# Products in fp32 in place of sums of fp16 halves, in a decoder layer

### What is the reference?

```python
# time mixing
R = _time_interp(x, EPS_R) @ Wr.T + br          # K and V likewise, with their own weights
e = jnp.exp(jnp.clip(W + K, -20.0, 10.0))
past_attention = jnp.cumsum(e * V, axis=1)
past_energy = jnp.cumsum(e, axis=1)
WKV = (shift(past_attention) + eu * V) / (shift(past_energy) + eu)
out = (jax.nn.sigmoid(R) * WKV).reshape(n, t, -1) @ Wo.T + bo
x = layernorm(x + out)
# cross-attention
q = layernorm(x) @ Wq + bq
k = layernorm(ctx) @ Wk + bk
v = layernorm(ctx) @ Wv + bv
attn = softmax(q @ k.T * E ** -0.5)
x = layernorm(x + (attn @ v) @ Wo + bo)
# feed-forward: quantise, w1, depthwise convolution, silu, quantise, w2
x = layernorm(x + ffn(x))
```

### What was edited?

The time-mixing products K, V and R, the query products, the scores and the weighted values each become one fp32 product per pair of operand tiles. The high and low halves and what makes them on ScalarE, VectorE and GpSimd are gone. The factor 1024 of the sums lies in the interpolated inputs alone. The keys are transposed in fp32, four tiles per bank pair and copy; values are copied once from PSUM. The row peaks still use fp16 copies (q16, keys16). The loads of the three large weight matrices stand behind those for the context. Per pair of tiles the scores have two products in place of five, one of 128 rows and one of 65 (64 channels and the shift).

```diff
-            for i, n in enumerate(("WrT", "WkT", "WvT")):
-                load(w32[:, i], a[n].rearrange("(k p) n -> p k n", p=P), "d_wrkv")
...
+            for i, n in enumerate(("WrT", "WkT", "WvT")):
+                load(wrkv[:, i], a[n].rearrange("(k p) n -> p k n", p=P), "d_wrkv")
             load(wo, a["WoT"].rearrange("(k p) n -> p k n", p=P), "d_wo")
...
-            for i in range(3):
-                eng.wait_ge(S["d_wrkv"], 48)
-                eng.activation(wrkv[0][:, i], w32[:, i], ACT.Copy, scale=WS).then_inc(S["w_hi"], 1)
...
+            for g in range(KG):
+                cs = slice(4 * g * P, min(4 * (g + 1), KT) * P)
+                eng.wait_ge(S["kt_ps"], 2 * g + 1)
+                eng.activation(keysT[:, 0, cs], ps[:, KEY_BANKS[g % 2][0], 0:cs.stop - cs.start], ACT.Copy).then_inc(S["kt_act"], 1)
             for k in range(0, KT, 2):
-                eng.wait_ge(S["kt_ps"], k + 1)
-                eng.activation(keysT[:, :, k * P:(k + 1) * P],
-                               ps16(6 + k % 2)[:, 0:4 * P].rearrange("p (b n) -> p b n", b=4), ACT.Copy).then_inc(S["kt_even"], 1)
-            for k in range(KT):
-                eng.wait_ge(S["v_sum"], k + 1)
-                eng.activation(vals[:, 0, k, 0:C], vrow[:, k % 2], ACT.Copy).then_inc(S["v_hi"], 1)
+                eng.wait_ge(S["v_ps"], k + 1)
+                eng.activation(vals[:, k, 0:C], ps[:, V_BANKS[k % 4], 0:C], ACT.Copy, scale=1 / WS).then_inc(S["v_even"], 1)
...
+                if u in (NU - 5, NU - 4):
+                    b = u - (NU - 5)
+                    h = DB if b else P
+                    eng.wait_ge(S["r_ps"], CT * (NCH - 1))
+                    eng.activation(keys16[0:h, b], keysT[0:h, b], ACT.Copy).then_inc(S["keys16_done"], 1)
...
                     eng.wait_ge(S["s_ps"], n + 1)
                     if n >= 3:
-                        eng.wait_ge(S["p_lo"], n - 2)
+                        eng.wait_ge(S["pv_ps"], n - 2)
                     eng.activation(p32[:, s], ps[:, SCORE_BANK + n % 2], ACT.Exp, bias=ln64, scale=1 / PS).then_inc(S["p_out"], 1)
-                    eng.wait_ge(S["p_out"], n + 1)
-                    if n >= 3:
-                        eng.wait_ge(S["pv_ps"], n - 2)
-                    eng.activation(p16[0][:, s], p32[:, s], ACT.Copy).then_inc(S["p_hi"], 1)
...
-            def weight_low(i):
-
-                raw, parts = w32[:, i], [w[:, i] for w in wrkv]
-                eng.wait_ge(S["w_hi"], i + 1)
-                stt(parts[1], raw, WS, parts[0], ALU.mult, ALU.subtract).then_inc(S["w_ready"], 1)
...
-                mm(dst, parts[0], wvw[:, 0, 0], True, False)
-                mm(dst, parts[1], wvw[:, 0, 0], False, False)
-                mm(dst, parts[0], wvw[:, 1, 0], False, False)
-                mm(dst, parts[2], wvw[:, 0, 1], False, False)
-                mm(dst, parts[3], wvw[:, 1, 1], False, True).then_inc(S["v_ps"], 1)
+                mm(dst, keysT[:, 0, cs], v32[:, 0], True, False)
+                mm(dst, keysT[0:DB + 1, 1, cs], v32[0:DB + 1, 1], False, True).then_inc(S["v_ps"], 1)
...
                 for k in range(KC):
-                    for hw, hx in ((0, 0), (0, 1), (1, 0)):
-                        last = mm(ps[:, bank], wrkv[hw][:, i, k, cs], xi[hx][:, j % 2, i, k], n == 0, n == 5)
-                        n += 1
+                    last = mm(ps[:, bank], wrkv[:, i, k, cs], xi[:, j % 2, i, k], k == 0, k == KC - 1)
...
                         for k in range(KC):
-                            for hw, hx in ((0, 0), (0, 1), (1, 0)):
-                                last = mm(ps[:, bank], qkw[:, hw, k, i * P:(i + 1) * P], zT[:, hx, k], m == 0, m == 5)
-                                m += 1
+                            last = mm(ps[0:h, bank], qkw[:, k, i * P:i * P + h], zT[:, k], k == 0, k == KC - 1)
...
-                for m, (kb, qb) in enumerate(((0, 0), (1, 0), (0, 1), (2, 2), (3, 3))):
-                    last = mm(ps[0:w, SCORE_BANK + n % 2], keysT[:, kb, k * P:k * P + w], qT[:, b, qb], m == 0, m == 4)
+                dst = ps[0:w, SCORE_BANK + n % 2]
+                mm(dst, keysT[:, 0, k * P:k * P + w], qT[:, b, 0], True, False)
+                last = mm(dst, keysT[0:DB + 1, 1, k * P:k * P + w], qT[0:DB + 1, b, 1], False, True)
...
-                    for m, (hp, hv) in enumerate(((0, 0), (0, 1), (1, 0))):
-                        last = mm(ps[:, t, 0:C + 1], p16[hp][0:w, s, q], vals[0:w, hv, k], k == 0 and m == 0,
-                                  k == KT - 1 and m == 2)
+                    last = mm(ps[:, t, 0:C + 1], p32[0:w, s, q], vals[0:w, k], k == 0, k == KT - 1)
```

More of the change, by code:

```diff
@@ L37 @@
 NX = NCH * KT
+KG = -(-KT // 4)
 DB = D2 - P
@@ L104 @@
 K_BANK = 0
+KEY_BANKS = ((6, 7), (0, 4))
+V_BANKS = (1, 2, 3, 5)
 def v_bank(u):
@@ L121, in decoder_layer @@
         xres = sb("xres", [P, NT, C])
-        keysT = sb("keysT", [P, 4, KT * P], F16)
-        vals = sb("vals", [P, 2, KT, C + 1], F16)
-        qkw = sb("qkw", [P, 2, KC, 256], F16)
+        keysT = sb("keysT", [P, 2, KT * P])
+        vals = sb("vals", [P, KT, C + 1])
+        qkw = sb("qkw", [P, KC, 256])
         cvec = sb("cvec", [P, C])
@@ L153, in take @@
             return v if dt == F32 else v.bitcast(dt)
-        wrkv = [take(3 * KC * HC, F16).rearrange("p (i k n) -> p i k n", i=3, k=KC) for _ in range(2)]
+        wrkv = take(3 * KC * HC).rearrange("p (i k n) -> p i k n", i=3, k=KC)
         wo = take(CT * C).rearrange("p (k n) -> p k n", k=CT)
@@ L159, in decoder_layer @@
         xi0 = at[0]
-        xi_all = take(2 * 2 * 3 * KC * CH, F16)
-        xi = [xi_all.rearrange("p (h b i k n) -> p h b i k n", h=2, b=2, i=3, k=KC)[:, h] for h in range(2)]
+        xi = take(2 * 3 * KC * CH).rearrange("p (b i k n) -> p b i k n", b=2, i=3, k=KC)
         xtt0 = at[0]
         xtt = take(2 * KC * CH)
-        xtmp, xsum = (xtt.rearrange("p (w k n) -> p w k n", w=2, k=KC)[:, w] for w in range(2))
-        xint = [xsum, w1q[:, :, :].rearrange("p k n -> p (k n)").bitcast(F32).rearrange("p (k n) -> p k n", k=KC)]
+        xtmp = xtt.rearrange("p (w k n) -> p w k n", w=2, k=KC)
         decw = take(HC, F16)
@@ L191, in decoder_layer @@
         wvo32 = take(2 * C).rearrange("p (k n) -> p k n", k=2)
-        m232 = take(2 * C).rearrange("p (k n) -> p k n", k=2)
         v32 = take(2 * C).rearrange("p (k n) -> p k n", k=2)
[L195 to L199, removed]
         at[0] = XB = 8192
-        zh = take(2 * TPC * C, F16).rearrange("p (h t n) -> p h t n", h=2, t=TPC)
+        z = take(TPC * C).rearrange("p (t n) -> p t n", t=TPC)
         at[0] = xi0
-        qT = take(2 * 4 * CH, F16).rearrange("p (b k n) -> p b k n", b=2, k=4)
-        q64 = take(2 * CH).rearrange("p (k n) -> p k n", k=2)
+        keys16 = take(2 * KT * P, F16).rearrange("p (b n) -> p b n", b=2)
+        assert at[0] <= xi0 + 3 * KC * CH
+        q16 = take(2 * CH, F16).rearrange("p (k n) -> p k n", k=2)
+        qT = take(2 * 2 * CH).rearrange("p (b k n) -> p b k n", b=2, k=2)
         p32 = take(3 * CH).rearrange("p (s n) -> p s n", s=3)
-        p16 = [take(3 * CH, F16).rearrange("p (s n) -> p s n", s=3) for _ in range(2)]
         assert at[0] <= xtt0
         at[0] = xtt0
-        zT = take(2 * KC * CH, F16).rearrange("p (h k n) -> p h k n", h=2, k=KC)
+        zT = take(KC * CH).rearrange("p (k n) -> p k n", k=KC)
         cprod = take(C)
@@ L253, in decoder_layer @@
                      "idents ones ctx_zero ramp_made td_zero xt_zero x_plus_bo "
[L254 to L257, removed]
+                     "dec_ready colprep "
+                     "ctx_var ctx_seed ctx_normed keys_one vals_one kt_ps kt_act kt_dve keys16_done "
+                     "kq_ps kq_ready m2_ps wvo_copied vb_ps vb_ready xw_ready v_ps v_even v_odd "
+                     "xi_u xi_s "
                      "k_ps kw_ps v_mm r_ps eu_out e_out er_out eu_clip e_clip "
@@ L311, in _ @@
             load_xt(1)
-            eng.wait_ge(S["kblk_ready"], 2)
+            eng.wait_ge(S["kt_ps"], 2 * KG)
             for j in range(NCH):
@@ L350, in _ @@
                      allow_small_or_imprecise_dtypes=True).then_inc(S["ramp_made"], 1)
-            for i in range(3):
[L352 to L366, removed]
+            eng.memset(keysT[:, 1, :], XS).then_inc(S["keys_one"], 1)
+            eng.memset(vals[:, :, C:C + 1], XS).then_inc(S["vals_one"], 1)
             def clip(tile, sem):
@@ L395, in _ @@
                     clip_eu(u + 1)
-                if u < CT * (NCH - 1) and 2 <= c < 5:
-                    interpolate_low(j + 1, c - 2)
                 if u < NU:
@@ L459, in interpolate @@
                     eng.wait_ge(S[f"d_xt{b}"], 16 * (j // 2 + 1))
[L460 to L469, removed]
+                if n >= 2:
+                    eng.wait_ge(S["xi_s"], n - 1)
@@ L471, in _ @@
+                eng.activation(xtmp[:, n % 2], xtc[:, b, :, 2:CH + 2], ACT.Copy, scale=PS * (1.0 - EPS_RKV[i])).then_inc(S["xi_u"], 1)
             for i in range(3):
```

(147 more changed lines are left out.)

86 lines of the change are left out of this document (24 added, 62 removed).

### Where does the old version spend its time?

The page is one execution under the profiler, slowest core; times in us unless marked ns, Lnnn a source line. Parts: engine busy times, 40 slices in busy tenths (PEclk is TensorE's granted clock), DMA queues, the critical chain, the costliest instruction groups (busy, mean ns, idle before and its releaser), DMA issues.

```text
span 629.2 us, 7574 instructions
## 1 busy us (share of the span) xinstructions
PE 461.8 (73%) x2579; PEld 276.3 (44%) x2579; DVE 488.7 (78%) x948; ACT 332.9 (53%) x481; POOL 293.8 (47%) x270
## 2 busy tenths in 40 slices
PE   0265798999899899986989989978978927320770
PEld 0253444555445445553546556545534613110650
DVE  5676588997998999988784754876398566999894
ACT  2523466556546546552645736634455647964454
POOL 4311378887858858550323342668322210028510
PEclk9996899999999999988899989989898977955685
DMA  8705000000010000030000000000000000000003
GB/s 292 253 1 168 0 2 0 2 0 1 1 34 2 0 2 0 2 133 1 2 1 1 2 0 1 2 1 1 1 1 1 2 2 0 0 0 0 2 6 128
DMA packets 13290, 16.39 MB, mean 26 GB/s; under 512 B 1728, under 2 KB 11073, under 8 KB 13252
## 3 DMA queue, kind: packets, MB, share of 16 engines
q1 hardware_dynamic: 13252, 15.90, 7.6%
HBM read 13.81 MB, written 2.10 MB: 25 GB/s over the span
## 4 chain that ended last, share of the span: by engine, by line
DVE 42%; PE 32%; ACT 10%; issue 8%; POOL 7%; DMA 1%; ACTq 0%; DVEq 0%; POOLq 0%
PE ps L1190 30%; DVE reg L700 11%; DVE reg L1134 3%; DVE reg L887 3%; DVE stats L706 3%; POOL reg L401 2%; DVE xres L700 2%; DVE reg L1114 2%; DVE reg L696 2%; DVE xres L697 2%; POOL reg L335 2%; DVE reg L697 2%; ACT reg L469 2%; ACT xres L680 1%; ACT reg L560 1%
## 5 line engine op out<-in xcount | busy, mean ns | idle before, releaser
L1190 PE MATMUL ps<-reg 128*128 128x512 f16 (+2 forms) x892 | 203.9, 387 | 25.9 <-ACT reg L567 8.7
L1190 PEld LDWEIGHTS ps<-reg 128*128 128x128 f16 (+2 forms) x892 | 113.8, 130 | 113.8 <-ACT reg L567 13.8
L427 POOL TENSOR_TENSOR reg<-reg 128x512 f16<-128x512 f32 x52 | 62.3, 1199 | 138.3 <-ACT reg L594 136.9
L1190 PE MATMUL ps<-vals,reg 128*128 128x257 f16 (+1 forms) x624 | 79.6, 278 | 0.3 <-POOL reg L427 0.3
L1190 PE MATMUL ps<-reg,keysT 128*128 128x512 f16 (+1 forms) x260 | 68.9, 400 | 0.8 <-ACT reg L519 0.8
L590 ACT ACTIVATE reg<-ps,reg 128x512 f32<-128x512 f32 x52 | 35.6, 685 | 62.3 <-PE ps L1190 62.2
L1190 PEld LDWEIGHTS ps<-vals,reg 128*128 128x128 f16 (+1 forms) x624 | 60.4, 99 | 18.4 <-issue 1.3
L441 POOL TENSOR_TENSOR reg<-reg 128x512 f32<-128x512 f32 x17 | 29.9, 1793 | 63.4 <-ACT reg L638 63.4
L887 DVE TENSOR_REDUCE reg<-ps 128x1 f32<-128x512 f32 x64 | 33.9, 567 | 28.9 <-PE ps L1190 28.7
L700 DVE SCALAR_TENSOR_TENSOR reg<-ps,reg 128x512 f32<-128x512 f32 x64 | 43.0, 673 | 15.4 <-issue 7.5
L700 DVE SCALAR_TENSOR_TENSOR reg<-ps,ffc,reg 128x511 f32<-128x511 f32 (+2 forms) x56 | 45.6, 823 | 9.6 <-ACT reg L525 7.2
(11 more groups left out here) (176 smaller groups left out, 768.9 us busy)
## 6 DMA issues: line engine op xcount, KB each, us to landing
xres<-in_x SPq DMA_DIRECT2D x4, 512.0 KB, 5.6
out<-xres SPq DMA_DIRECT2D x4, 512.0 KB, 2.9
reg<-in_xw SPq DMA_DIRECT2D x1, 1280.0 KB, 7.5
xres<-in_ctx SPq DMA_DIRECT2D x1, 1152.0 KB
reg<-in_xT SPq DMA_DIRECT2D x2, 514.0 KB, 7.8
reg<-in_xT SPq DMA_DIRECT2D x2, 513.0 KB, 4.0
reg<-in_WrT SPq DMA_DIRECT2D x1, 1024.0 KB, 7.2
reg<-in_WkT SPq DMA_DIRECT2D x1, 1024.0 KB, 9.3
```

Of the source, the lines that this page charges most:

```text
L427: eng.tensor_tensor(p16[1][:, s], p32[:, s], p16[0][:, s], ALU.subtract).then_inc(S["p_lo"], 1)
L1190: return eng.matmul(out_, lhsT, rhs, start=start, stop=stop, skip_group_check=loose)
```

### What were the times without the change?

| | us |
|---|---|
| median of 3 runs (range) | 628.39 (627.6 to 629.4) |
| the profiled execution, its time | 631.02 |
| the profiled execution, its span | 629.2 |
| TensorE matmuls busy | 461.8 |
| VectorE busy | 488.7 |
| ScalarE busy | 332.9 |
| GpSimd busy | 293.8 |
| chain that ended last | VectorE 42%, TensorE 32%, ScalarE 10% |

### What did the forecast say?

TensorE was taken to bound the kernel where the change acts, with VectorE close behind. From 628 us: start -20, projections +36, attention +31, first queries -3, giving 672 us, range 657 to 687.

### Faster or slower?

Slower: a run takes 6.1% more time than it did.

The changed kernel takes 666.38 us (665.8 to 667.04, 4 runs) against 628.0 us (627.28 to 629.4) for the kernel before: ratio 1.0609, 95% interval 1.0587 to 1.0631. The profiled execution has a span of 665.2 us, 36.0 more than 629.2.

What follows compares the result with a forecast made beforehand.

Steps and rivals of the forecast that it cites:

- start: Before the projections: context loads ahead of weights, fp32 weight products about 11 us earlier, keys and values lose 9: -20 us.
- projections: K, V and R products go from 18 to 24 passes, +41 us over 32 tiles; VectorE's pace hides about 5: +36.
- first queries: Stage before the attention: the first query set loses its splitting of z, -3 us.
- attention: Scores and weighted values +56 us over 52 key tiles, queries +3; 28 of 59 vanish in covered VectorE waits: +31.
- The price of an fp32 product: On TensorE, an fp32 product is four passes: 0.85 us for 512 columns against 0.213 for one fp16 pass.
- The other side: Waits around TensorE hide nearly all added passes (projections +10, attention +5), start gives 25: near 615 us; chance of faster 0.04.

### Why was the prediction right, and which terms were off?

The forecast was 672 us (657 to 687), slower with a chance of 0.95; measured were 666.38 us, +38.4 where +44 had been forecast. The sum was start -20, projections +36, first queries -3, attention +31; the trace gives -25.6, +21.1, -1.0 and +41.3.

**The main cause.** An fp32 product takes four passes of TensorE where three fp16 ones had stood (two fp32 products, eight passes, for five in the scores), and TensorE bounded both long stages. At one column per cycle, the matmuls of the projections go from 179.0 to 220.2 us and those of the attention from 165.2 to 223.7; the stages grew by 21.1 and 41.3 us, and TensorE is busy 221.99 of 221.99 us in the first and 246.65 of 249.33 in the second. With only the scores and weighted values put back to their old number of passes, in fp16 and without any low halves, the attention fell from 249.33 to 198.77 us and the kernel to 616.29; with only the K, V and R products put back in that way, the projections fell from 221.99 to 190.55 and the kernel to 635.12.

**The price of an fp32 product** was read from columns and mean durations before the change: four passes, 0.85 us for 512 columns. The reading was loose, since 396 ns for an fp32 instruction of 256 columns less 278 ns for an fp16 pass of 257 is 118 ns, and not about 105. The price held: each product of 512 columns appears as two instructions of 592 ns against 383 ns for one fp16 pass, so each has one pass of 209 ns more.

**Projections: the term that was mis-sized.** Of the 41 us of added passes, "VectorE's pace hides about 5 of the difference, which leaves +36", the forecast said. 20 of the 41 us were hidden, and the stage grew by 21.1. The forecast took 184 us of passes in a stage of 197; in fact the stage held 179.0 us in 200.93 and so 21.9 of waits, of which 1.8 are left. Two further kernels tell what covered them. With 41 us of discarded passes added to the kernel before, splitting kept, the stage took 225.45 us: length alone removes 16.6 us of waits. With the old number of passes and no splitting it took 190.55: the absence of the splitting alone removes 10.4. The two overlap; together they remove 20.1. So VectorE busy 95% of a stretch did not set its length by itself: most of TensorE's 14.1 us of idle time was spent on ScalarE's exponentials (8.7 us) and VectorE's running sums (4.7 us), and none of it is left with the longer products.

**Attention: right by the size of its passes, short by a cost that was not seen.** The forecast let 28 of 59 us vanish, as waits for VectorE's row work that a longer TensorE step covers. Passes grew by 58.5 us, the query products and transposes included, and the stage by 41.3, so only 17 vanished. But 11.1 us of the growth come with the second product of each row peak, whose weight tile the change cut from 128 rows to 64. With 64 rows of zeros put back, at the same columns and the same number of matmuls, the stage took 238.27 us, +30.2 against before where +31 was forecast (28 vanished), and the kernel 653.1. The forecast counted columns, and columns do not show this cut; the diff as printed leaves its line out as well:

```diff
-                        last = mm(ps[:, bank, 0:w], qT[:, b, 2, q], keysT[:, 2, k0:k0 + w], False, True)
+                        last = mm(ps[:, bank, 0:w], q16[0:DB, 1, q], keys16[0:DB, 1, k0:k0 + w], False, True)
```

Here too both ways cover waits: 208.07 less 165.2 leaves 42.9 us before, 22.3 with the passes added and the splitting kept, and 14.6 with longer passes, no splitting and peak tiles of 128 rows; the changed kernel itself has 25.6. Of the 42.9 us TensorE was idle for 25.3, most of it for VectorE, as the forecast had it: 8.5 us for elementwise row work, 7.8 for the maxima of the peaks, 3.3 for the low half of the shift. 2.7 us of idle time are left after the change. The granted clock gave back some as well. It stood at its lower level for 16.4 us of the stage before (mean 0.96) and 7.0 us after (0.99), which is worth at most 4.7 us. The forecast did not have this term.

**First queries.** -1.0 us against -3. The same 64-row tiles stand in the peaks of this stage: with 128 rows it took 21.80 us in place of 23.94, 3.2 less than the 24.96 before. So the forecast missed here by that same cost.

**Start.** -25.6 us against -20. With the three large weight matrices loaded ahead of the context again, the small first products began at 24.41 in place of 16.36 us and the projections at 54.84 in place of 47.93, and the kernel took 673.96 us: 6.9 us are the order of the loads. 7.4 are the folding products' wait for the splitting on VectorE, and 11.3 the shorter way from them to the first projection (the matrices' halves, keys and values). The terms were right in kind. The fp32 folding products, 9 us on the chain, began at 21.55 in place of 36.39 us, 14.8 earlier where 11 was forecast; the way behind them lost 10.7 where 9 was forecast.

**Where the total landed.** The errors cancel in part: 15 us too much in the projections and 6 too little gain at the start, against 10 too little in the attention and 2 too much gain in the first queries. That 666 came out so near to 672 is partly luck: the cost of the 64-row tiles, which the forecast did not have, made up for most of the overpriced projections. Without it the kernel took 653.1 us, below the range.

**The other side.** The way to a faster kernel was that the waits hide nearly all added passes. They hide half of them in the projections and less than a third in the attention. The waits to be covered were 21.9 and 42.9 us, against 41.2 and 58.5 us of new passes, so even with no wait left both stages had to grow, by 19.3 and 15.6 us where +10 and +5 had been set for this way.

### What carries over to other kernels?

Where one engine bounds a stage and waits in it as well, price a longer step as passes less the waits it can cover, and find those waits as the stage's length less its passes, not from the busy shares of the other engines. That sets the least growth; how many of the waits go has to be measured, and here it was 20.1 of 21.9 us in one stage and 17.3 of 42.9 in the other. One fp32 product in place of three fp16 products adds a third to TensorE's passes. Here it paid only at the start, where it ended the splitting on three other engines, and cost time in both stages that TensorE bounds. A matmul's price is also in its weight load: a shorter contraction saves no column, and at 64 rows it cost time here.

### What did the runs show of the hardware that was not expected?

A weight load of 64 rows behind a matmul of 128 rows, and the next load of 128 rows behind it, were not hidden: the loads begin at 317.16, 317.89 and 318.21 us where with 128-row tiles they begin at 314.94, 315.37 and 315.59. From the start of a pair's first product to the start of what follows it is 0.63 us in place of 0.43 for 512 columns, and 0.27 in place of 0.06 for 65. Over the 36 full and 12 short pairs of the attention that makes 9.5 of the 11.1 us. About 0.5 more is the low clock, which held for 7.0 us of the stage in place of 6.1; the other 1.1 us are not told apart.

The number format is not the cause, and a tile of fewer than 128 rows alone is not either. A change from 128 to 65 rows in the fp32 scores did not do this: their products follow at 0.43 us, the time of their passes. In the kernel whose scores were put back to short fp16 products, tiles of 65 rows in fp16 stand beside the peaks' 64-row ones. The step from a 128-row product to one of 65 rows is 0.216 us and the step back 0.220, over 52 score groups, while that into a 64-row product is 0.312 and back 0.319. The loads there, of 65 rows and of a peak's first product (merged, 0.32 us), then of the peak's second product:

```profile
356.27 0.32 PEld L1094 LDWEIGHTS ps<-reg 65*128 65x128 f16 x2
357.02 0.09 PEld L1094 LDWEIGHTS ps<-reg 64*128 64x128 f16 x1 [0.43 <-issue]
```

The Trainium skill, TensorE: Matmul & The Clock Gate, section "The mechanism", says that weight loads overlap with running matmuls only when the row groups differ, and in the same section that a load into the background weight buffer is pulled ahead of them too. The trace does not bear out the first as a rule for whole tiles: loads of 128 rows behind products of 128 rows, on the same rows, are hidden (in the projections 220.2 us of passes take 221.99 us), and those beside the 64-row tile, which uses half of the same rows, are not. What in the engine decides it stays open.

The granted clock was 0.50, its lower level of 1.2 GHz, from 290.6 to 300.9 us of the changed kernel. It fell 0.9 us into an idle wait of 2.21 us, in which VectorE finished the peaks; four transposes of the shift and a second wait of 0.83 us followed, and from 293.86 us on TensorE was busy all through until the clock rose. The attention pays for that with 7.0 us at half clock. The kernel before had the same at this place, from 295.3 to 302.1 us, so it is no cost of the change. With peak tiles of 128 rows the first chunk of the attention, which holds the low clock, took 62.69 us where the next one took 59.01.

```profile
293.86:300.00 6.14, 6.14 (x8) 2.50 (x9) 1.81 (x8) 0.69 (x1) 0.00 (x0) 0.50 0.00 0
```
